# A DLRM interaction tower on one core: one more split tile, another order of VectorE's work, and a re-cut start

**Trace summary.** How to read it: one execution, slowest core, us unless ns; L and a number is a source line. 1 busy time by engine, 2 the same in 40 slices (tenths; PEclk the granted TensorE clock), 3 DMA queues, 4 the chain that set the end, 5 groups by cost and what they waited for, 6 DMA issues and landing times.

```text
span 2016.2 us, 27061 instructions
## 1 busy us (share of the span) xinstructions
PE 1997.4 (99%) x6984; PEld 1311.2 (65%) x6984; DVE 1944.2 (96%) x912; ACT 1615.0 (80%) x3094; POOL 1835.9 (91%) x891
## 2 busy tenths in 40 slices
PE   7999999999999999999999999999999999999999
PEld 3566666666666666666666666666666666666664
DVE  5999999999999999999999999999999999999991
ACT  4878878878878878878878888788788788788772
POOL 3799999999999999999999999999999999999950
PEclk9999999999999999999999999999999999999999
DMA  7545555545555554554554555554555554555520
GB/s 224 204 172 190 185 171 180 195 171 178 191 176 173 191 181 170 187 188 166 185 194 166 180 199 167 173 205 167 171 199 175 171 199 174 173 190 184 173 106 0
DMA packets 106339, 355.09 MB, mean 176 GB/s; under 512 B 25938, under 2 KB 66802, under 8 KB 82131
## 3 DMA queue, kind: packets, MB, share of 16 engines
q1 hardware_dynamic: 96050, 343.34, 49.4%
q0 software_dynamic: 8192, 8.40, 1.8%
q10 hardware_dynamic: 2080, 3.17, 0.5%
HBM read 313.12 MB, written 16.78 MB: 164 GB/s over the span
## 4 chain that ended last, share of the span: by engine, by line
PE 94%; POOL 1%; ACT 1%; DMA 1%; issue 1%; SPq 1%; DVE 0%; ACTq 0%; POOLq 0%; DVEq 0%
PE acc L620 92%; POOL low L330 1%; PE acc L609 1%; PE h_a L695 1%; PE acc L695 1%; PE h_b L695 1%; POOL gath L318 1%; ACT acc L752 0%; ACT h_b L733 0%; DMA gath<-in_tables,rows_sb 0%; DMA front<-x_twice 0%; SPq L417 0%; ACT high L715 0%; DMA x<-x_twice 0%; DMA x_twice<-gath 0%
## 5 line engine op out<-in xcount | busy, mean ns | idle before, releaser
L330 POOL TENSOR_TENSOR low<-cut,high 128x1024 fp32r<-128x1024 f32 x504 | 1193.4, 2395 | 56.3 <-ACT high L715 45.4
L715 ACT ACTIVATE high<-cut 128x2048 fp32r<-128x2048 f32 x378 | 725.4, 1919 | 323.1 <-DVE cut L512 299.9
L620 PE MATMUL acc<-whole,w_sb 128*128 128x512 f32 x1764 | 797.6, 592 | 0.0
L318 POOL DMA_INDIRECT gath<-in_tables,rows_sb x256 | 593.3, 2318 | 70.6 <-issue 67.9
L620 PE MATMUL acc<-high,w_high 128*128 128x512 f32 x1512 | 552.6, 446 | 1.7 <-ACT relu L764 1.2
L620 PEld LDWEIGHTS acc<-whole,w_sb 128*128 128x128 f32 x1764 | 334.0, 189 | 321.1 <-issue 301.5
L620 PE MATMUL acc<-high,w_low 128*128 128x512 f32 x1512 | 468.7, 391 | 0.0
L620 PE MATMUL acc<-low,w_high 128*128 128x512 f32 x1512 | 405.5, 390 | 4.0 <-POOL low L330 4.0
L512 DVE TENSOR_TENSOR cut<-x,front 128x2048 f32<-128x2048 f32 x126 | 393.5, 3124 | 0.0
L620 PEld LDWEIGHTS acc<-high,w_high 128*128 128x128 f32 x1512 | 280.6, 189 | 151.2 <-issue 106.9
L620 PEld LDWEIGHTS acc<-low,w_high 128*128 128x128 f32 x1512 | 283.8, 188 | 65.5 <-POOL low L330 5.7
(11 more groups left out here) (62 smaller groups left out, 982.0 us busy)
## 6 DMA issues: line engine op xcount, KB each, us to landing
front<-x_twice SPq DMA_DIRECT2D x126, 1024.0 KB, 8.2
back<-x_twice SPq DMA_DIRECT2D x63, 2048.0 KB
x<-x_twice SPq DMA_DIRECT2D x63, 512.0 KB, 3.8
x_twice<-gath SPq DMA_DIRECT2D x256, 64.0 KB, 1.6
squares_parts<-squares_high SPq DMA_DIRECT2D x504, 32.0 KB
squares_parts<-squares_low SPq DMA_DIRECT2D x252, 32.0 KB
gath<-in_tables,rows_sb POOLq DMA_INDIRECT x256
back<-x_twice SPq DMA_DIRECT2D x8, 256.0 KB, 8.7
```

The source lines that it names most:

```text
L318: pool.indirect_dma_start(gath[p][:, j * DIM:(j + 1) * DIM], None, tables, bass.IndirectOffsetOnAxis(ap=rows_sb[p][:, j:j + 1], axis=0),). ...
L330: op = pool.tensor_tensor(l[:, e, :], made(c, unit)[:, e, :], h[:, e, :].bitcast(f32), ALU.subtract)
L620: last = pe.matmul(acc[:, cols], w, x[:, cols], start=start, stop=stop)
L715: act.activation(h[:, 0:n, :], made(c, unit)[:, 0:n, :], ACT.Copy).then_inc(high_made, 1)
```

**Starting point.**

| what | value |
|---|---|
| median of 3 runs | 2017.46 us (2017.29 to 2018.43) |
| the profiled execution | 2018.02 us, span 2016.2 us |
| busy: TensorE / VectorE / ScalarE / GpSimd | 1997.4 / 1944.2 / 1615.0 / 1835.9 us |
| busy in 31 us from 1000 us: the same four | 31.00 / 31.00 / 25.78 / 29.92 us |
| VectorE: unit product with `h_b` or `h_a` (PSUM), mean | 2275 ns |
| VectorE: unit product with `x` (SBUF), mean | 3124 ns |
| ScalarE: high part of one tile; relu of layer 1, mean | 1064; 1132 ns |
| GpSimd: low part of one tile, mean | 2395 ns |
| chain that ended last | 94% on TensorE |

**Task.**

```python
def cin(x0, Ws, bs):                       # x0: (1024, 32, 64)
    h, finals = x0, []
    for i in range(2):                     # Ws[0]: (128, 32*32), Ws[1]: (128, 64*32)
        z = einsum('bhd,bmd->bhmd', h, x0).reshape(batch, H * 32, 64)
        out = relu(einsum('bcd,oc->bod', z, Ws[i]) + bs[i][None, :, None])
        if i == 0: h, f = out[:, :64], out[:, 64:]
        else: f = out
        finals.append(f)
    return concatenate(finals, 1).sum(-1)  # (1024, 192)

z = cin(e, ...);  h = concatenate([z, dense_ctx], 1)
y = relu(relu(h @ W_top1 + b_top1) @ W_top2 + b_top2) @ W_top3
```

**Modification.** One tile more is split (the first of unit `a1`, low on VectorE), so 14 are split and 6 whole. VectorE's products are in another order, and its low parts stand in one block behind layer 0's products. For chunks from 3 on, ScalarE copies `x4` into PSUM's `h_a` (`lift`), and layer 0's products read it there. The relu of layer 1 is made in place in PSUM (`acc1`), ahead of ScalarE's other work of a step, and VectorE sums it from there; TensorE's layer 1 of the next chunk waits for that sum. TensorE uses the high parts of a unit earlier than its low parts. The store of a chunk is 2 transfers, not 4. At the start, chunk 0's first half comes from the first two of the four gathers, its loads are fewer, and 5 matmuls on weights, not 12, stand ahead. GpSimd keeps its 8 lows and 4 gathers for each chunk.

```diff
 L0 = [("l0", 0), "squares", ("l0", 1)]
-L1 = [("b", 0), ("a", 0), ("b", 1), ("a", 1), ("b", 2), ("b", 3), ("a", 2), ("a", 3)]
+L1 = [("b", 0), ("b", 1), ("b", 2), ("a", 0), ("a", 1), ("a", 2), ("a", 3), ("b", 3)]
+L1_USES = [("b", 0), ("a", 0), ("b", 1), ("b", 3), ("b", 2), ("a", 1), ("a", 2), ("a", 3)]
 
 POOL_LOWS = {("b", 0): 2, ("b", 1): 2, ("b", 2): 2, ("l0", 1): 2}
-DVE_LOWS = {("a", 2): 2, ("a", 3): 1, ("l0", 0): 2}
...
 HALVES0 = 2
 HALF = COLS // HALVES0
 FIRST = [(h, ("l0", j)) for h in range(HALVES0) for j in range(2)]
-FIRST += [(h, u) for h in range(HALVES0) for u in L1[:4]]
+FIRST += [(h, (k, j)) for h in range(HALVES0) for j in (0, 1) for k in "ba"]
 FIRST_FRONT = len(FIRST)
-FIRST += [(h, u) for h in range(HALVES0) for u in L1[4:]]
+FIRST += [(h, (k, j)) for h in range(HALVES0) for k in "ba" for j in (2, 3)]
 FIRST_SLOTS = 6
-WARM = 12
+WARM = 5
 RING_WHOLE = 4
 RING_CUT = 3
 PARTS = 3
...
-        relu1 = sb("relu1", [OUTS, COLS])
+        high_one = [sb(f"high_one{r}", [128, 1, COLS], f32r) for r in range(SINGLES)]
+        low_one = [sb(f"low_one{r}", [128, 1, COLS], f32r) for r in range(SINGLES)]
         squares = cut[RING_CUT - 1][0:FIELDS, 1, :]
         squares_full = sb("squares_full", [128, PER_GROUP * DIM])
         squares_high = sb("squares_high", [128, PER_GROUP * DIM], f32r)
...
@@ -350,9 +372,9 @@
                 low_part(c, ("b", 0))
                 if exists(after(ahead(c))):
                     rows(after(ahead(c)))
-                low_part(c, ("b", 1))
                 if exists(ahead(c)):
                     low_squares(ahead(c))
+                low_part(c, ("b", 1))
                 low_part(c, ("b", 2))
                 if exists(after(ahead(c))):
                     gather(after(ahead(c)))
...
                 w = PER_GROUP * DIM
-                for g in range(GROUPS):
-                    done = first_stored[g // (GROUPS // HALVES0)] if is_zero(c) else stored[p]
-                    src = gath[p][g * FIELDS:(g + 1) * FIELDS, :].rearrange("f (a n) -> f a n", a=1)\
-                        .to_broadcast([FIELDS, 2, w])
-                    dst = x_dram[bass.ds(number(c), 1), :, :, g * w:(g + 1) * w].rearrange("a r f n -> (a f) r n")
-                    sp.dma_start(dst, src).then_inc(done, 16)
+                to = twice(c)
+                for r in range(2):
+                    dst = bass.AP(to.tensor, to.offset + r * FIELDS * COLS, [[COLS, FIELDS], [w, GROUPS], [1, w]])
+                    sp.dma_start(dst, gath[p][:, :]).then_inc(stored[p], 16)
...
-                        sp.dma_start(squares[:, g * w:(g + 1) * w], squares_full[g * FIELDS:(g + 1) * FIELDS, :])\
-                            .then_inc(first_squares_in, 16)
+                first_store(h)
+            sp.wait_ge(first_stored[0], 32)
+            for u in range(0, PAIR):
+                sp.dma_start(front[0][:, u, half(0)], first_shift(u, 0)).then_inc(first_front0_in[0], 16)
+            sp.dma_start(squares[:, half(0)], twice((0, 0))[0:FIELDS, half(0)]).then_inc(first_squares_in[0], 16)
+            sp.wait_ge(first_stored[1], 32)
+            sp.dma_start(x4[:, half(1)], first_x4(1)).then_inc(first_x4_in[1], 16)
+            for u in range(0, PAIR):
+                sp.dma_start(front[0][:, u, half(1)], first_shift(u, 1)).then_inc(first_front0_in[1], 16)
+            for u in range(PAIR, FRONT):
+                sp.dma_start(front[0][:, u, half(1)], first_shift(u, 1)).then_inc(first_front1_in[1], 16)
+            sp.dma_start(squares[:, half(1)], twice((0, 0))[0:FIELDS, half(1)]).then_inc(first_squares_in[1], 16)
             store((0, 1))
...
                 if unit == ("l0", 0):
-                    dve.wait_ge(x4_in, number(c) * 16)
+                    if is_lifted(c):
+                        dve.wait_ge(lifted, number(c) - (LIFTED - 1))
+                    else:
+                        dve.wait_ge(x4_in, number(c) * 16)
                     dve.wait_ge(front0_in[p], (c[0] + p) * 16)
...
-                x = x4 if kind == "l0" else h_a if kind == "a" else h_b
+                x = h_b if kind == "b" else h_a if kind == "a" or is_lifted(c) else x4
                 a = x[:, :].rearrange("p (a n) -> p a n", a=1).to_broadcast([128, PAIR, COLS])
...
 
             def sums1(c):
-                dve.wait_ge(acc1_free, number(c) + 1)
+                dve.wait_ge(relu1_made, number(c) + 1)
                 dve.tensor_reduce(feats1[:, bass.ds(number(c) * CHUNK, CHUNK)],
-                                  relu1[:, :].rearrange("p (b d) -> p b d", d=DIM),
+                                  acc1[:, :].rearrange("p (b d) -> p b d", d=DIM),
                                   mybir.AxisListType.X, ALU.add).then_inc(summed1, 1)
...
 
             def step(c):
                 product(c, ("b", 0))
-                product(c, ("a", 0))
                 product(c, ("b", 1))
-                product(c, ("a", 1))
                 sums1(before(c))
                 product(c, ("b", 2))
-                product(c, ("b", 3))
+                product(c, ("a", 0))
+                product(c, ("a", 1))
                 product(c, ("a", 2))
                 product(c, ("a", 3))
+                product(c, ("b", 3))
                 if exists(ahead(c)):
                     product(ahead(c), ("l0", 0))
+                    product(ahead(c), ("l0", 1))
+                low_part(c, ("a", 1))
                 low_part(c, ("a", 2))
-                if exists(ahead(c)):
-                    product(ahead(c), ("l0", 1))
                 low_part(c, ("a", 3))
                 if exists(ahead(c)):
...
-                use(c, ("l0", 0), acc0, start=True)
+                if not is_one(c):
+                    pe.wait_ge(h_a_ready, number(c) - 1)
+                high_use(c, ("l0", 0), acc0, start=True)
+                low_use(c, ("l0", 0), acc0)
                 pe.wait_ge(squares_in, number(c) * (16 * SQUARE_MOVES))
                 banks(acc0, w0_sq_parts[:, :], squares_parts[:, :]).then_inc(unit_used, 1)
-                use(c, ("l0", 1), acc0, stop=True)
+                high_use(c, ("l0", 1), acc0)
+                low_use(c, ("l0", 1), acc0, stop=True)
 
             def layer1(c):
-                pe.wait_ge(acc1_free, number(c))
-                for unit in L1:
-                    use(c, unit, acc1, start=unit == L1[0], stop=unit == L1[-1])
+                pe.wait_ge(summed1, number(c))
+                high_use(c, ("b", 0), acc1, start=True)
+                high_use(c, ("b", 1), acc1)
+                low_use(c, ("b", 0), acc1)
+                whole_use(c, ("a", 0))
+                high_use(c, ("b", 2), acc1)
+                low_use(c, ("b", 1), acc1)
+                high_use(c, ("a", 1), acc1)
+                whole_use(c, ("b", 3))
+                low_use(c, ("b", 2), acc1)
+                low_use(c, ("a", 1), acc1)
+                high_use(c, ("a", 2), acc1)
+                high_use(c, ("a", 3), acc1)
+                low_use(c, ("a", 2), acc1)
+                low_use(c, ("a", 3), acc1, stop=True)
 
             for _ in range(WARM):
...
 
+            def lift(c):
+                act.wait_ge(x4_in, number(c) * 16)
+                act.wait_ge(unit_made, count(pairs, c, ("a", 3), back=2))
+                act.activation(h_a[:, :], x4[:, :], ACT.Copy).then_inc(lifted, 1)
+
             def spread_a(c):
                 if is_one(c):
                     act.wait_ge(first_made, first(1, ("a", 3)))
+                elif exists(after(c)):
+                    act.wait_ge(unit_made, count(pairs, after(c), ("l0", 1)))
                 else:
...
                 else:
-                    act.wait_ge(unit_used, count(order, c, L1[-1]))
-                if not is_zero(c):
-                    act.wait_ge(summed1, number(c))
-                act.activation(relu1[:, :], acc1[:, :], ACT.Relu, bias=b1_sb[:, 0:1]).then_inc(acc1_free, 1)
+                    act.wait_ge(unit_used, count(order, c, L1_USES[-1]))
+                act.activation(acc1[:, :], acc1[:, :], ACT.Relu, bias=b1_sb[:, 0:1]).then_inc(relu1_made, 1)
 
             act.wait_ge(w0_in, 48)
...
-            act.activation(squares_full[:, :], gath[0][:, :], ACT.Square).then_inc(first_squared, 1)
+            act.wait_ge(first_stored[0], 32)
+            act.dma_start(x4[:, half(0)], first_x4(0)).then_inc(first_x4_in[0], 16)
+            for u in range(PAIR, FRONT):
+                act.dma_start(front[0][:, u, half(0)], first_shift(u, 0)).then_inc(first_front1_in[0], 16)
             for h in range(HALVES0):
-                act.wait_ge(first_stored[h], 16 * GROUPS // HALVES0)
-                for g in range(GROUPS):
-                    act.dma_start(x4[g::GROUPS, half(h)], twice((0, 0))[0:FIELDS, half(h)]).then_inc(first_x4_in[h], 16)
-                for g in range(GROUPS):
-                    act.dma_start(front[0][g::GROUPS, PAIR:FRONT, half(h)], first_shifts(g, PAIR, FRONT, h))\
-                        .then_inc(first_front1_in[h], 16)
```

(152 more changed lines are left out.)

12 lines of the change are left out of this document (3 added, 9 removed).

**Forecast.** The prediction took TensorE's own work to set the pace, with VectorE and GpSimd tuned to the same length. From 2017.5 us it took 25 us for the middle and 4 us for the start: 1988 us, range 1974 to 2006.

**Effect.** Run time went down by 1.3%.

The changed kernel takes 1991.41 us in the median of four runs (1988.74 to 1996.01), against 2017.65 us for the kernel before (now the median of four runs as well): a ratio of 0.9873 with a 95% interval from 0.9861 to 0.9886. It is faster by 26 us, 1.3%. The four runs of the changed kernel lie 7 us apart, in the order of TensorE's mean granted clock: 1.000 in the shortest, 0.998 in the two in the middle, 0.996 in the longest.

The account below looks back on a forecast made before the run.

Parts of the forecast that it names:

- 0.37 us: Middle, TensorE: one tile moved from whole (1.73 us) to split (1.36 us) saves 0.37 us a chunk.
- three engines were tuned to the same length: Middle: TensorE's work sets the pace, VectorE and GpSimd match its 30.39 us chunk; a gain needs all three shorter.
- layer 0's product of 4.01 us: Middle, VectorE: this product should take 2.28 us; with one more low of 1.2 us, its chunk shortens by about 0.5 us.
- shrink a little: Middle, GpSimd: gathers, 2.83 us beside VectorE's work on SBUF, should shrink a little; no size given.
- the case in which GpSimd paces the kernel at 30.4 us or more: Middle: GpSimd's first low waits for the relu, 30.9 us a chunk, about 2045 us; staying at 30.4 us gives 2013 us.
- forecast 25 us: Middle: TensorE's saving comes through, 62 times 0.40 us, 25 us.
- 0.03 us: Middle, TensorE: three stretches of whole tiles instead of four save perhaps 0.03 us more a chunk.
- 0.40 us a chunk: Middle, TensorE: total saving a chunk, 0.37 us for the tile and 0.03 us for fewer stretches of whole tiles.
- forecast 4 us off: Start: chunk 0's wait ends with a load at 26.8 us; a half after two gathers and fewer issues save 4 us.
- the sum of layer 1 in place ties the engines together: Middle: the sum ties TensorE, ScalarE, VectorE and GpSimd into one loop; strongest way to a slower end, about 2045 us.

**Why the prediction was right, and where its terms were off.**

**The main cause.** The kernel got 26 us faster mainly because TensorE, which works without a gap from chunk to chunk, has less work: one tile more is split, that is done in three fp32r matmuls instead of one f32 matmul. With that tile whole again and all else as changed, the kernel took 2010.65 us, so the tile is worth 19 us, 0.32 us a chunk (29.97 against 30.29). The prediction took 0.37 us for it from weight loads of the trace; that part of its argument held, a little too large.

**The rest of the change is what lets the tile pay.** The prediction said that three engines were tuned to the same length and all had to get shorter. That is shown from two sides: the tile alone, put into the kernel before, made it 2100.98 us, and the changed kernel with layer 0's operand read from SBUF took 2089.66 us. How much the other parts count (the new order of products and of high and low parts, the relu in place, the store in two transfers) was not tested one by one.

**What linked VectorE and GpSimd.** The prediction expected layer 0's product of 4.01 us to take 2.28 us with a PSUM operand, which came out, and saw that gathers beside VectorE's work on SBUF take longer, but it gave no rule. The trace of the kernel before has one, seen in these rows of its timeline:

```profile
998.95 2.34 POOL L330 TENSOR_TENSOR low<-cut,high 128x1024 fp32r<-128x1024 f32 x1
...
1003.37 2.28 DVE L544 TENSOR_TENSOR low<-cut,high 128x2048 fp32r<-128x2048 f32 x1
...
1004.58 1.88 POOL L318 DMA_INDIRECT gath<-in_tables,rows_sb  x1 [0.30 <-issue]
...
1008.90 2.28 DVE L544 TENSOR_TENSOR low<-cut,high 128x2048 fp32r<-128x2048 f32 x1
1008.97 3.03 POOL L318 DMA_INDIRECT gath<-in_tables,rows_sb  x1 [0.30 <-issue]
```

Layer 0's first product ran from 999.44 to 1003.45 us, until 2.16 us after GpSimd's low ended (1001.29 us), which is nearly the 2.28 us of a whole undisturbed product. The gathers that start at 1004.58 and 1008.97 us end 0.81 and 0.82 us after VectorE's lows end (1005.65 and 1011.18 us). Of the gathers read from 100 to 1930 us, all 236 of the kernel before start inside a VectorE instruction with two SBUF operands and end 0.81 to 0.84 us after it; in the changed kernel 59 of 236 do, the others take 0.94 to 0.96 us. The Trainium skill, "SBUF — State Buffer", section "Who interferes with whom", says that a VectorE instruction with two SBUF inputs and a GpSimd instruction that reads SBUF exclude each other, and that the first to issue holds the shared ports to its end; the trace agrees (4.01 us against 2.28 us). The same section infers that such a two-operand instruction doesn't stall GpSimd's descriptor work; here indirect gathers are stalled by it (3.03 us against 0.95 us), and the measurement decides. No run here tells whether it is the descriptor work that waits or the gather's reading of its row numbers, which lie in SBUF.

**GpSimd's gathers were mis-sized.** The prediction let them "shrink a little". They went from a mean of 2318 ns to 986 ns, so GpSimd got over 5 us of room a chunk, and the case in which GpSimd paces the kernel at 30.4 us or more was much further off than it gave it credit for.

**The middle: forecast 25 us, measured 30 us.** From chunk 2 to chunk 63, taken at the matmuls on the squares, which come once a chunk, the changed kernel took 30.0 us less, and about 19 us of it is the tile. In the kernel before, chunks lie 30.32 to 30.46 us apart in the steady part and 30.40 us in the median, while the kernel with the same 13 split tiles and the changed rest holds 30.28 to 30.29 us. So 0.11 us a chunk of the length before, nearly 7 us in all, did not come from the number of split tiles. The prediction counted 0.03 us of it, for three stretches of whole tiles instead of four, which the kernel with 13 split tiles and the changed rest has too; the rest it took for TensorE's own work. Its 0.40 us a chunk thus came close to the measured 0.43 us partly by luck: 0.37 and 0.03 were 0.32 and 0.11. Most of the remaining 4 us lies in the first chunks: the distances from chunk 2 to chunk 3, 4 and 5 were 34.0, 31.5 and 31.0 us before, 31.9, 29.97 and 29.97 us after, and 32.2, 30.29 and 30.28 us with the tile whole again, so they shrank with the rest of the change. For the 0.11 us a chunk the timeline of the kernel before shows a likely place, where layer 0 begins behind ScalarE's last sum of `acc0`:

```profile
1014.06 0.22 ACT L752 ACTIVATION_READ_ACCUMULATOR acc<-acc,b_sb  x1
...
1014.41 0.30 PEld L620 LDWEIGHTS acc<-high,w_high 128*128 128x128 f32 x2 [0.28 <-issue]
```

The sum ends at 1014.28 us and the weight load follows at 1014.41 us; in the changed kernel these sums lie in the middle of the step. That part of the 0.11 us lies there is read from the rows and not tested by itself.

**The start: forecast 4 us off, measured 0.7 us on.** This step failed. The prediction took its 4 us from a load of chunk 0 that landed at 26.8 us. But that was the load of the chunk's second half, and TensorE, busy on weights and on the first half until 26.76 us, stood still for it only 1.38 us, in its single gap before the end of chunk 0's first part. More could have been gained only by an earlier first half with fewer matmuls on weights ahead of it, and the first half came no earlier. Two gathers instead of four brought its rows 0.7 us earlier (10.60 against 11.31 us), but the fewer, larger loads took longer (7.07 us for the last of them, while the median of the smaller ones before was 4.4 us), and VectorE's first product started at 21.28 us, where it had started at 20.54 us. On top of that TensorE, idle for 5.35 us after its 5 matmuls on weights, ran chunk 0's first four matmul records in 3.51 us instead of 1.98 us, in a stretch with a mean granted clock of 0.83. With 12 matmuls put back, these took 1.88 us at 1.00, and chunk 0's first part ended 1.9 us earlier, 1.3 us before that of the kernel before: even at the full clock the re-cut start was worth about the 1.38 us of the gap, not 4.

**The end: not in the forecast, 2.8 us on.** The prediction saw that the sum of layer 1 in place ties the engines together, but priced it for the middle, where layer 0's matmuls hide it. The new order costs once, between the last two chunks, where TensorE stands still for 3.10 us (1.20 us before) and then runs at the lower clock for some 3 us. The wait that ended last there is not the sum, which was done at 1929.79 us, but ScalarE's high part of the last chunk, which stands behind the relu and let TensorE go on at 1930.50 us. As an estimate from these times, the sum in place alone would have held TensorE for 2.4 us (from 1927.40 to 1929.79 us).

So 1988 us stood against 1991.41 us partly because errors cancelled: the middle gave 5 us more than forecast, and the start and the end 4.7 and 2.8 us less, each read from the profiled executions.

**What to carry to other kernels.**

When several engines are without a gap, take work off the slowest one only together with the waits that tie the others: the same tile that gave 19 us cost 83 us without them, in the place tried. Look at VectorE instructions with two SBUF operands that run beside GpSimd; one operand in PSUM freed both engines at once here. Before a landing time is put down as a gain, look for the wait of the slowest engine that it ended: here a load that landed at 26.8 us had held TensorE for 1.38 us. An order or a shared buffer that ties engines together is paid for where nothing is left to hide it, here at the last chunk.

**What the runs showed of the hardware that was not expected.**

An indirect gather issued by GpSimd waits for the end of the VectorE instruction with two SBUF operands in which it starts, and ends 0.81 to 0.84 us after it (236 of 236 in the kernel before), while beside products with a PSUM operand it takes 0.95 us. VectorE's sum over `relu1` in SBUF, with one operand, ran for 1.20 us beside a GpSimd low, and all 64 such sums of the kernel before took 1.20 to 1.22 us. A gap of 3.10 us in TensorE's work near the end was followed by matmuls at the lower clock level, while one of 1.20 us in the kernel before was not.
